# Softmax attention with scores in PSUM: items handled in groups of four, with one exponential instruction for two items

**Profile.** How to read it: one execution, slowest core, us unless ns; L and a number is a source line. 1 busy time by engine, 2 the same in 40 slices (tenths; PEclk the granted TensorE clock), 3 DMA queues, 4 the chain that set the end, 5 groups by cost and what they waited for, 6 DMA issues and landing times.

```text
span 703.2 us, 23325 instructions
## 1 busy us (share of the span) xinstructions
PE 611.5 (87%) x9044; PEld 400.4 (57%) x9044; DVE 395.0 (56%) x1000; ACT 387.2 (55%) x1042; POOL 310.5 (44%) x351
## 2 busy tenths in 40 slices
PE   3667879899969999999999999999998999999960
PEld 2456635566645567556565665665654666665540
DVE  4763377886453655546646655655522666666540
ACT  4665245556545565665656656656664555555530
POOL 4645000107852351632615403404300688888885
PEclk9755589999989999999999999999999999999995
DMA  9554079344655456555455363363302355545430
GB/s 266 163 134 119 34 186 219 77 94 90 150 132 113 93 111 128 121 120 111 107 110 128 83 116 80 78 126 80 76 23 63 57 75 69 73 65 73 66 35 0
DMA packets 113452, 71.06 MB, mean 101 GB/s; under 512 B 9728, under 2 KB 106624, under 8 KB 113344
## 3 DMA queue, kind: packets, MB, share of 16 engines
q1 hardware_dynamic: 82512, 43.69, 29.5%
q0 software_dynamic: 15696, 15.10, 12.4%
q10 hardware_dynamic: 15136, 10.78, 5.8%
HBM read 21.26 MB, written 23.36 MB: 63 GB/s over the span
## 4 chain that ended last, share of the span: by engine, by line
PE 49%; DMA 10%; issue 7%; POOL 5%; DVE 3%; SPq 3%; ACT 2%; POOLq 0%; DVEq 0%; ACTq 0%
PE bank L776 9%; PE bank L755 8%; PE bank L728 7%; PE bank L922 6%; DMA out<-stack 5%; DMA stack<-parts 5%; PE bank L742 4%; PE bank L911 3%; PE bank L806 3%; POOL out L516 2%; SPq L371 2%; PE bank L803 2%; PE bank L904 2%; PE bank L721 1%; POOL sorted_keep L478 1%
## 5 line engine op out<-in xcount | busy, mean ns | idle before, releaser
L606 ACT ACTIVATE probs<-bank 128x320 f32<-128x320 f32 (+1 forms) x512 | 194.9, 412 | 131.4 <-PE bank L755 123.5
L755 PE MATMUL bank<-stack 123*128 123x160 bf16 (+1 forms) x1024 | 134.1, 230 | 15.7 <-ACT probs L606 13.7
L486 POOL TENSOR_TENSOR x_res<-x_res,bo_sb 128x512 f32<-128x512 f32 x16 | 21.2, 1327 | 282.7 <-DVE x_res L1110 282.7
L755 PEld LDWEIGHTS bank<-stack 123*128 123x128 bf16 x1024 | 76.0, 98 | 112.0 <-issue 53.8
L516 POOL DMA_INDIRECT out<-stack x80 | 124.4, 1555 | 26.9 <-issue 17.1
L1079 DVE TENSOR_REDUCE neg_max<-bank 128x8 f32<-128x512 f32 x128 | 87.6, 688 | 71.1 <-PE bank L742 70.2
L776 PE MATMUL bank<-probs,v_sb 128*18 128x160 f32 (+1 forms) x2048 | 114.2, 295 | 0.1
L922 PE MATMUL bank<-gu_sb,stack 128*128 x160 | 82.2, 596 | 0.3 <-ACT stack L661 0.3
L478 POOL DMA_INDIRECT sorted_keep<-send,slot x64 | 67.7, 1058 | 27.5 <-issue 14.6
L742 PE MATMUL bank<-stack 120*32 120x64 bf16 x4096 | 62.2, 197 | 2.9 <-issue 1.4
L742 PEld LDWEIGHTS bank<-stack 120*32 120x32 bf16 x4096 | 58.0, 98 | 7.1 <-issue 1.9
(11 more groups left out here) (131 smaller groups left out, 993.4 us busy)
## 6 DMA issues: line engine op xcount, KB each, us to landing
stack<-parts SPq DMA_DIRECT2D x180, 128.0 KB
sorted_keep<-blank ACTq DMA_DIRECT2D x10, 528.0 KB, 7.7
stack<-sorted_keep SPq DMA_DIRECT2D x80, 66.0 KB, 2.0
x_res<-in_x SPq DMA_DIRECT2D x16, 256.0 KB, 4.8
xnT_keep<-dn_sb ACTq DMA_DIRECT2D x16, 256.0 KB, 3.9
xnT<-xnT_keep SPq DMA_DIRECT2D x16, 256.0 KB, 2.6
gu_sb<-in_wgu POOLq DMA_DIRECT2D x16, 256.0 KB, 3.3
out<-x_res SPq DMA_DIRECT2D x15, 256.0 KB, 7.1
```

Of the source, the lines that this page charges most:

```text
L606: act.activation(probs[:, j % 4, :, 0:width], second_bank[j % 2][:, :].rearrange("p (u w) -> p u w", u=2)[:, :, 0:width], ACT.Exp).then_in ...
L755: last = nc.tensor.matmul(second_bank[j % 2][:, u * 256:u * 256 + width], stack[n % SLOTS][0:ROWS_K, h, 1, k0:k0 + P], stack[n % SLOTS][0: ...
```

**Old kernel.**

- median of three runs: 705.52 us (703.54 to 706.38)
- the profiled execution: 705.01 us, its span 703.2 us
- PE busy: 611.5 us (87%)
- ACT busy: 387.2 us (55%)
- DVE busy: 395.0 us (56%)
- granted TensorE clock, mean: 0.926 of full speed
- L606 exponentials, x512: 194.9 us busy, mean 412 ns
- L755 second scores, x1024: 134.1 us busy, mean 230 ns, 15.7 us idle before
- L776 values, x2048: 114.2 us busy, mean 295 ns
- L1079 maxima, x128: 87.6 us busy, mean 688 ns

**Reference program.**

```python
xn = _layernorm(x)
# attention: 16 heads of 8, causal, a window of 32 keys
scores = jnp.einsum('bhqd,bhkd->bhqk', Q, K) / math.sqrt(8)
allowed = (col <= row) & (row - col < 32)
attn = softmax(jnp.where(allowed, scores, -inf))
att = jnp.einsum('bhqk,bhkd->bhqd', attn, V) ... @ Wo.T + bo
# feed-forward: 16 experts, the best one for each token, and one shared
mask = one_hot(top_k(logits, 1))
scores = sigmoid(logits) * mask
masked_inputs = scores.T[:, :, None] * xn[None, :, :]
gate, up = split(einsum('eth,ehf->etf', masked_inputs, gate_up_proj), 2)
expert_out = einsum('etf,efh->eth', up * silu(gate), down_proj)
shared = silu(xn @ w_gate.T) * (xn @ w_up.T) @ w_down.T
out = x + att + shared + expert_out.sum(axis=0)
```

**Change tried.** The eight PSUM banks are dealt out anew: four hold second scores, one first scores (two before), one attention sums (two before), and two stay shared. TensorE issues the second scores of four items one after the other at j = 0, 4, 8 and 12, then two quads of values, then one unit of first scores. ScalarE takes two items with one exponential, at odd j. The first units and the splitting of the maxima, which were at j = 1, 3, 5 and 7, are now at j = 0, 4, 8 and 12, and the places of `turn`, `back`, `sum` and `max` move from 3, 6, 8 and 10 to 4, 7, 9 and 14. What ScalarE and VectorE do beside moves with them, except for the gates (j = 0 and 11), `q` (12) and `k` (14), which keep their places. Around the expert tiles only the names of the banks change.

```diff
@@ -78,7 +78,7 @@
     return 2 * four + r % 2, r // 2
-POST = {3: "turn", 6: "back", 8: "sum", 10: "max"}
+POST = {4: "turn", 7: "back", 9: "sum", 14: "max"}
 EVEN = {1: ("v", 0), 5: ("v", 1), 12: ("q", 0), 14: ("k", 0)}
 ODD = {0: ("gate", 0), 1: ("up", 0), 11: ("gate", 1), 13: ("up", 1)}
@@ -257,9 +257,13 @@
             return parts_first if i == 0 else parts
-        bank = [ctx.enter_context(nc.psum_tensor(f"bank{b}", [P, 512], F32)) for b in range(8)]
-        first_bank, second_bank, att_bank, shared_bank = bank[0:2], bank[2:4], bank[4:6], bank[6:8]
-        turn_bank, logit_bank = bank[4:6], bank[2:4]
+        score_banks = ctx.enter_context(nc.psum_tensor("score_banks", [P, 4, 512], F32))
+        fine_bank, att_bank, shared_a, shared_b = (
+            ctx.enter_context(nc.psum_tensor(n, [P, 512], F32)) for n in ("fine_bank", "att_bank", "shared_a", "shared_b"))
+        score_bank = [score_banks[:, b, :] for b in range(4)]
+        shared_bank = [shared_a[:, :], shared_b[:, :]]
+        turn_bank, logit_bank = score_bank[0:2], score_bank[2:4]
+        gu_bank, row_bank, h_bank = score_bank[0:2], score_bank[2:4], [fine_bank[:, :], att_bank[:, :]]
         x_loaded = [sem(f"x_loaded{b}") for b in range(4)]
...
@@ -583,7 +587,7 @@
                 step.wait(act, att_added, QUADS * (n + 1))
                 wait_last(act, shared_out, [("turn", n - 1, 0)], step)
-                act.activation(att[:, :, :].rearrange("p s n -> p (s n)"), att_bank[n % 2][:, :],
+                act.activation(att[:, :, :].rearrange("p s n -> p (s n)"), att_bank[:, :],
                                ACT.Copy).then_inc(att_taken, 1)
             def take_back(n, step):
@@ -600,17 +604,20 @@
             def batch(n, i, step):
                 for j in range(ITEMS):
-                    width = K_ITEM[item(j)[1]][2]
-                    step.wait(act, second_out, ITEMS * n + j + 1)
-                    step.wait(act, att_added, QUADS * n + j // 2 - 1)
-                    act.activation(probs[:, j % 4, :, 0:width],
-                                   second_bank[j % 2][:, :].rearrange("p (u w) -> p u w", u=2)[:, :, 0:width],
-                                   ACT.Exp).then_inc(exp_done, 1)
-                    if j == 1 and n >= 1:
+                    if j % 2 == 1:
+
+                        quad, width = j // 2, K_ITEM[item(j)[1]][2]
+                        at = 2 * (quad % 2)
+                        step.wait(act, second_out, ITEMS * n + j + 1)
+                        step.wait(act, att_added, QUADS * n + quad - 1)
+                        act.activation(probs[:, at:at + 2, :, 0:width],
+                                       score_banks[:, at:at + 2, :].rearrange("p b (u w) -> p b u w", u=2)[:, :, :, 0:width],
+                                       ACT.Exp).then_inc(exp_done, 1)
+                    if j == 2 and n >= 1:
                         take_att(n - 1, step)
-                    if j == 6 and n >= 1:
+                    if j == 7 and n >= 1:
                         take_back(n - 1, step)
-                    if j == 10 and n + MAX_LEAD < BATCHES:
+                    if j == 14 and n + MAX_LEAD < BATCHES:
                         take_max(n + MAX_LEAD, step)
                     if n % 2 == 1 and i + 1 < PAIRS and j in (0, 11):
                         take_gate(i + 1, (0, 11).index(j), step)
...
@@ -733,13 +740,13 @@
                 if unit == 0:
                     step.wait(pe, stack_loaded[n % SLOTS], 96 * (n // SLOTS + 1))
-                step.wait(pe, max_taken, UNITS * n + unit - 1)
+                step.wait(pe, max_taken, UNITS * n + unit)
                 for k in range(GROUPS):
                     h = GROUPS * half + k
                     for blk in range(P // WINDOW):
                         q0 = side * P + blk * WINDOW
                         k0 = max(0, q0 - WINDOW)
-                        last = nc.tensor.matmul(first_bank[unit % 2][blk * WINDOW:(blk + 1) * WINDOW, k * BAND:(k + 1) * BAND],
+                        last = nc.tensor.matmul(fine_bank[blk * WINDOW:(blk + 1) * WINDOW, k * BAND:(k + 1) * BAND],
                                                 stack[n % SLOTS][0:ROWS_Q, h, 0, q0:q0 + WINDOW],
                                                 stack[n % SLOTS][0:ROWS_Q, h, 1, k0:k0 + BAND], start=True, stop=True)
                 last.then_inc(first_out, 1)
@@ -749,10 +756,10 @@
                 k0, q0, width = K_ITEM[side]
                 if j == 0:
                     step.wait(pe, max_loaded, 16 * (n + 1))
-                step.wait(pe, exp_done, ITEMS * n + j - 1)
+                step.wait(pe, exp_done, QUADS * n + j // 2 - 1)
                 for u in range(2):
                     h = 2 * heads + u
-                    last = nc.tensor.matmul(second_bank[j % 2][:, u * 256:u * 256 + width],
+                    last = nc.tensor.matmul(score_bank[j % 4][:, u * 256:u * 256 + width],
                                             stack[n % SLOTS][0:ROWS_K, h, 1, k0:k0 + P],
                                             stack[n % SLOTS][0:ROWS_K, h, 0, q0:q0 + width], start=True, stop=True)
                 last.then_inc(second_out, 1)
@@ -761,11 +768,11 @@
                 four, side = divmod(quad, 2)
                 (_, q0, width), i = K_ITEM[side], n // 2
-                step.wait(pe, exp_done, ITEMS * n + 2 * quad + 2)
+                step.wait(pe, exp_done, QUADS * n + quad + 1)
                 if quad == 0:
                     if n % 2 == 0:
                         shared_wait_used(pe, [("v", i, 0), ("v", i, 1)], step)
-                    step.wait(pe, att_taken, n - 1)
+                    step.wait(pe, att_taken, n)
                 for u in range(4):
                     h = 4 * four + u
                     group, place = h % GROUPS, h // GROUPS
@@ -773,7 +780,7 @@
                     values = v_sb[i % 2][:, 2 * (n % 2) + side, group, :, :].rearrange("p s e -> p (s e)")
-                    last = nc.tensor.matmul(att_bank[n % 2][row:row + 2 * (DH + 1), col:col + width],
+                    last = nc.tensor.matmul(att_bank[row:row + 2 * (DH + 1), col:col + width],
                                             values[:, place * (DH + 1):(place + 2) * (DH + 1)],
                                             probs[:, 2 * (quad % 2) + u // 2, u % 2, 0:width],
                                             start=(four == 0 and side == 0), stop=(side == 1), skip_group_check=True)
@@ -859,14 +866,16 @@
             def batch(n, i, step):
                 for j in range(ITEMS):
-                    second_scores(n, j, step)
-                    if j % 2 == 1:
-                        if j >= 3:
-                            add_values(n, j // 2 - 1, step)
-                        elif n >= 1:
-                            add_values(n - 1, QUADS - 1, step)
-                        if j // 2 < UNITS and n + MAX_LEAD < BATCHES:
-                            first_scores(n + MAX_LEAD, j // 2, step)
+                    if j % 4 == 0:
+                        for k in range(4):
+                            second_scores(n, j + k, step)
+                        for quad in (j // 2 - 2, j // 2 - 1):
+                            if quad >= 0:
+                                add_values(n, quad, step)
+                            elif n >= 1:
+                                add_values(n - 1, QUADS + quad, step)
+                        if n + MAX_LEAD < BATCHES:
+                            first_scores(n + MAX_LEAD, j // 4, step)
                     for use in shared_uses_after(n, j):
                         shared_use(*use, step)
@@ -875,7 +884,8 @@
                 batch(2 * i + 1, i, step)
             over_pairs(pair)
-            add_values(BATCHES - 1, QUADS - 1, plain)
+            for quad in (QUADS - 2, QUADS - 1):
+                add_values(BATCHES - 1, quad, plain)
             for what in ("turn", "back", "sum"):
                 shared_use(what, BATCHES - 1, 0, plain)
...
@@ -1124,13 +1134,13 @@
             def batch(n, i, step):
                 for j in range(ITEMS):
-                    if j % 2 == 1 and j // 2 < UNITS and n + MAX_LEAD < BATCHES:
-                        take_first(n + MAX_LEAD, j // 2, step)
-                        if j // 2 == UNITS - 1:
+                    if j % 4 == 0 and n + MAX_LEAD < BATCHES:
+                        take_first(n + MAX_LEAD, j // 4, step)
+                        if j // 4 == UNITS - 1:
                             split_max(n + MAX_LEAD, step)
-                    if n >= 1 and j == 4:
+                    if n >= 1 and j == 5:
                         normalise(n - 1, step)
-                    if n >= 1 and j == 10:
+                    if n >= 1 and j == 11:
                         add_rest(n - 1, step)
                     if n % 2 == 1 and i + 1 < PAIRS:
                         if j in (1, 12):
@@ -1167,10 +1177,7 @@
                 for unit in range(UNITS):
                     take_first(n, unit, plain)
```

(25 more changed lines are left out.)

**Outcome.** The kernel now needs 15.7% more time.

The changed kernel takes 817.47 us (median of four runs, 813.07 to 822.28) against 705.95 us for the kernel before, taken again beside it: a ratio of 1.157, with an interval of 1.152 to 1.162. It is 111.5 us slower.

The account below looks back on a forecast made before the run. TensorE was taken to bound the batch loop. Waits of 6.1 us per pair of batches made 92 us for 15 pairs; a third off left 62 us added, giving 767 us, 8 times in 10 between 725 and 800.

Parts of the forecast that it names:

- TensorE is the bound, and what ScalarE saves is worth nothing: Batch loop: TensorE is busy 95.18 of 100 us, so ScalarE's savings are worth time only where TensorE waits for it.
- second scores behind exponentials held up by q, k and tanh: Even batches' last group waits 1.7 us more, behind q and k; odd batches' first group about 1.3 more, behind tanh.
- `back` right behind `turn`: `back` directly follows `turn` in odd batches, exposing reciprocal, normalisation and hand-overs: 1.0 us, and 0.3 in even batches.
- `max` right behind the last maxima: The last maxima, 688 ns and four short steps, come just ahead of `max`: 0.5 us in each batch.
- the exponential behind `max`: In odd batches, the exponential that follows `max` adds a wait of 0.8 us.
- the discount: Batch loop: a third off the 92 us of waits, for overlap and hand-overs spared by grouped matmuls, leaving 62 us.
- The first term: End of even batches: TensorE waits about 2.8 us for exponentials behind q and k, 1.7 more than before.
- The strongest way to the other side: Batch loop: groups of four remove hand-overs in TensorE's 4.8% idle time, saving 15 us, kernel 690 us; faster had chance 0.10.

**Why the prediction was right in direction and wrong in size.**

The forecast was 767 us, between 725 and 800 us with 8 chances in 10, and slower with 0.86. The kernel took 817.5 us.

**The main cause.** Nearly all of the 111 us are waits of TensorE on results that it needs right behind the work that starts them. TensorE's idle time in the batch loop grew from 31.8 to 133.8 us, 102 of the 117 us between the profiled spans. What makes them is the order of work: with the new banks, the fused exponentials and the scores of four items issued together, but the values, first scores, shared products and the work of ScalarE and VectorE left at their old places, the kernel took 732.5 us (1.029 of before). The rest of the diff brings it to 817.5. And when, in the changed kernel, only the back transpose and the sum were put a group later and ScalarE did its exponentials first, it took 750.0 us. The order of work does not account for all that is left there: the largest wait of that kernel, 33.7 us ahead of the `k` product, goes back to a DMA on which ScalarE waits before it can take q.

**Right: TensorE is the bound, and what ScalarE saves is worth nothing.** ScalarE's busy time fell from 387.2 to 361.3 us. With the new banks, the fused exponential and the old order the kernel took 713.3 us, with the same banks and single exponentials 715.5 us, and the intervals of the two overlap. The Trainium skill, Perfetto Trace Analysis, in the section Optimizing Scalar/DVE Operations, says that grouping into larger operations can improve throughput if the engine is saturated. This case's trace agrees from the other side: ScalarE was busy for 55% of the span before, and the larger operations brought no time.

**Right in kind: where the waits would arise.** The prediction listed four: second scores behind exponentials held up by q, k and tanh; `back` right behind `turn`; `max` right behind the last maxima; and the exponential behind `max`. The longest waits of the loop after stand ahead of these instructions: 46.8 us ahead of the second scores, 31.4 ahead of `back`, 33.7 ahead of `max`. For `max` a part of it has another cause, told below the table.

**Wrong: the discount.** The waits listed came to 92 us, and a third was taken off because "the waits cover one another in part" and grouped matmuls would spare hand-overs, which left 62 us (two thirds of 92 are 61). That step is the main miss: 30 of the 55 us between the forecast and the growth of the profiled span. The other 25 are 10 by which the loop's idle time grew beyond the sum (102 us), 7 of busy time in the loop and 8 outside it. That the waits cover one another did not show: putting the back transpose and the sum a group later gave back 35.7 us, doing ScalarE's exponentials first some 31 (by one run of two; the other gave 13), and both together 67.5. That grouped matmuls spare time did show, but it was small beside the waits. In the changed kernel TensorE's busy time in the loop was 422.2 us against 415.3 before, at a granted clock of 0.91 against 0.97. In the kernel with both edits, whose groups are the same, it was 398.9 us at 0.94, so 16 us less than before, while the idle time was 95.2 us against 31.8.

**Sizes of the terms, as growth against before, for about 15 pairs of batches:**

| wait of TensorE | forecast | measured |
|---|---|---|
| second scores for exponentials | 3.8 x 15 = 57 us | 46.8 - (13.7 - 6.3) = 39 us |
| `back` for the normalised sums | 1.3 x 15 = 20 us | 31.4 - 5.3 = 26 us |
| `max` | 1.0 x 15 = 15 us | 19.3 + 12.6 + 1.8 - 2.2 = 32 us |
| `turn`, for its bank | none | 5.9 - 1.9 = 4 us |

The 6.3 us taken out are one wait of the kernel before, at 199.66 us, behind a q that ScalarE could not take before a DMA had landed; after, one of 6.7 us ahead of `k` has the same source. The measured terms make 101 of the 102 us. The forecast's 92 came near them partly by luck: the exponentials were overcharged by 18 us and `max` was undercharged by 17.

The first term, the wait of the second scores at the end of an even batch, was worked out on top of a wait of 1.09 us behind q and k, taken as regular. It was not: the kernel before waited ten times in its loop for an exponential, 6.3 us at most and 0.2 at least, and the wait of 1.09 us came after ScalarE had itself waited 1.49 us for the DMA before q. After the change TensorE waited 1.6 us there in each even batch from 340 to 480 us, and not the 2.8 of the forecast.

`max` was charged at half. In odd batches it waited up to 1.4 us, 19.3 us in all, until VectorE had made `gated`: `max` takes the shared bank in which the gate product stands, and VectorE takes that product only after it has reduced and split the maxima. In the odd batch that ends at 351 us, the maxima were ready 0.6 us before `gated`, so by an estimate from that one batch the bank makes somewhat less than half of these 19.3 us, and the maxima the rest. The forecast followed the data, from maxima to `max`, and not the bank. `back` waited 1.48 us in an odd batch instead of 1.0, since VectorE took the maxima of the first scores ahead of the normalisation.

**Not in the forecast: the stretch ahead of the loop, the clock and the DMA.** The loop began 7 us later (96.2 instead of 89.3 us). With the new banks alone, the order of work being that of before, it began at 95.6 us; so that part is the banks', and all in all they cost about 10 us (4 to 14). The clock granted to TensorE in the loop fell from 0.97 to 0.91 of full speed. The 7 us of additional busy time in the loop are a balance of that and of what grouping spares; no run sets the clock apart from the waits.

The DMA that copies the parts of q and k into the stack bears on what a repair can bring: q of the next pair waits until it has landed. In the changed kernel ScalarE waited for it only twice, 12.9 us in all. With the back transpose and the sum a group later the loop was faster, and it waited 11 times, 52.2 us in all; TensorE's wait of `k` for q came up behind that, 23.3 us.

**The strongest way to the other side**, that the idle time of before was hand-overs which groups of four remove (690 us), found no support in the idle time, which rose in every kernel with groups of four. It is true of busy time alone, by the 16 us above.

**What to carry to other kernels.**

When an engine that is the bound works through one list, count for every product what stands between it and its user, on that engine's list and on the list of each engine in between; bunching independent work moves all of it to one side and leaves the dependent pairs bare. Follow the banks as well as the data: a product that takes a bank waits for whatever reads that bank last, wherever that stands in its engine's list. And sum such waits in full: short ones that recur in every batch add up. When a repair gives less than the wait that it removes (here 36 of some 62 us), ask what released the engine that released this one: here the next limit was a DMA two steps away.

**What the runs showed of the hardware.**

In one stretch behind two waits TensorE ran at half the granted clock for some microseconds, at 1.2 instead of 2.4 GHz. In the kernel with `back` and `sum` a group later (windows; the third figure from the end is the granted clock):

```profile
353.20:357.00 3.80, 3.80 (x54) 2.26 (x55) 1.68 (x3) 0.00 (x0) 2.38 (x5) 0.50 0.18 64
```

Its timeline shows two waits, 2.00 and 1.57 us, just ahead, and the same 16 passes of the values at either speed:

```profile
350.14 1.12 PE L722 MATMUL shared_b<-xnT,wk_sb 128*128 128x512 f32 x2 [2.00 <-ACT q L578]
...
353.11 0.61 PE L762 MATMUL score_banks<-stack 123*128 123x128 bf16 x4 [1.57 <-ACT probs L613]
353.65 1.16 PE L783 MATMUL att_bank<-probs,v_sb 128*18 128x160 f32 x16
...
359.84 0.69 PE L783 MATMUL att_bank<-probs,v_sb 128*18 128x160 f32 x16
```

1.16 against 0.69 us. From 348.00 to 353.20 us TensorE had been busy for 1.6 of 5.2 us; from 353.20 on it was busy throughout, the clock stayed at 0.50 until 359 us, and from 359.84 to 361 it was 1.00. The Trainium skill, TensorE: Matmul & The Clock Gate, in the section What's actually happening, states that the gate has only two settings, half and full rate, and nothing between. These rows agree: means between the two, such as the 0.91 of the loop, mix stretches of 0.50 and of 1.00.

The six transfers of `parts` into the stack (128 KB each), issued over some 4 us, held ScalarE's next q for 11.5 us from the first issue in the kernel before (301.99 to 313.45 us), and for 11.0 and 11.6 us in the kernels with `back` and `sum` later and with both edits.
